# An LSTM with a residual on one Trainium2 core: TensorE's loop written out, and the preparation of its first steps laid out anew

## The chip, the cores and the metric

One core of one Trainium2 chip. The metric is device microseconds of one execution of the kernel, the median of three runs.

## The reference

The batch is 32 rows, with 128 steps and 512 features; the hidden size is 512. All is float32.

```
xz = x @ Wx + b                        # (32, 128, 2048)
for t in 0..127:
    z = xz[:, t] + h @ Wh              # Wh is 512 x 2048
    i, f, o = sigmoid(z[:, 0:512]), sigmoid(z[:, 512:1024]), sigmoid(z[:, 1024:1536])
    g = tanh(z[:, 1536:2048])
    c = f * c + i * g
    h = o * tanh(c)
    out[:, t] = x[:, t] + h
```

h starts as an input (`cond_1024`), c as zero.

## The kernel before

**Layout.** The four gates' 2048 columns are cut in four strips of 512, one for each group of 32 partitions of a PSUM buffer; a strip holds the same 128 hidden units of all four gates. A product of x or h (32 rows) with a weight takes, for one of four slices of 128 features (kc), one *group* of four matmuls of 512 columns, one for a strip, side by side in TensorE's array (`product_kc`, L245). Six PSUM buffers z0 to z5 are used in turn, one a step, and a seventh is spare.

**Three ways of multiplying.** (1) Float32, for the first steps: a step's h product, and its x product (`x32_kc`, L257), are four kc each. (2) Split: a float32 number is scaled and split into a float16 high part (ScalarE, or VectorE for Wx) and a float16 rest (VectorE, `split_lo` L667, `split_x`); high by high, high by low and low by high make 3 x 4 = 12 groups (`x_part` L265, `h_part` L279). h is split from step 6 (`N32`) on. x is float32 up to step 6 and split from step 7 (`NX32`) on. (3) Pairs: from step 24 (`TS`) on two steps' x products are made together by a scheme with seven block products instead of eight (`block_product` L292, `even_block` L317, `odd_block` L330), on sums and differences of quarters of x (`x_sums`, `xa_rest`, `xa_hi_direct`, `xa_hi_sums`) and of Wx. Those of Wx are called T: eight sums by `t_sum` (L771) in steps 5 to 12 on VectorE, their high halves by `t_half` (ScalarE, steps 12 to 19), their rests by `t_rest` (L787, VectorE, steps 13 to 20). A pair's block products are 42 groups of 256 columns, 21 of them in each step.

**Order of a step.** TensorE: h product of step t, then work that doesn't depend on h (the x product of a later step). ScalarE (`gates` L441): sigmoid and tanh in two halves, each on its half of the columns, then tanh of the transposed c (L457). VectorE (`cell`, L696): forget (L700), let in, add, transpose, and with that the new h in float32 or split (`plain_h` L750, `scaled_h` L759). TensorE waits for the first half of h, then the second. After their part of a step ScalarE and VectorE each do what is written behind it for that step, in their one order, and what is written there is in front of the next step's gates and cell.

**The filler.** Before the pairs the x product is given out by a table: `X_DUE[t]` (L56) is the count of groups that must be done by the end of step t. In steps 6 to 19 that is 10.42 a step.

**Preparation.** The scale of Wx comes from the largest magnitude (VectorE L854), that of Wh from means of ScalarE (L546), that of x from means over eight steps (`x_mean` L526, three for the first 24 steps, 13 more in steps 5 to 11, two a step). Each goes over GpSimd (L956) and a chain of small VectorE operations (`power` L653, `common_scales` L679). Wh's high half is made in eight pieces on ScalarE (`wh_half` L507: two in step 1, two in 2, three in 3, one in 4), its rest in eight on VectorE. `rescale` (L513) brings a buffer's float32 sum to the common scale.

**Start.** SyncE issues every load. The bias is one row of 2048 numbers; TensorE spreads it over the partitions by a float32 product with a column of ones (L350), ScalarE copies it out (L538) and seeds six PSUM buffers with it (`seed`, L460). TensorE opens the six buffers by products with zeros (L345), then makes 24 groups of 64 columns on the spare buffer (L356), and then the x products of steps 0 to 4 with the weights as they land: the first kc in two column halves (L367), the others whole (L260).

**Loops.** Steps 0 to 29 and 120 to 127 are written out on TensorE, ScalarE and VectorE; steps 30 to 119 are a loop of 15 turns (`Fori(LOOP0, LOOP1)`) of six steps on each of the three (L420, L612, L922).

Of the kernel before, what the change touches and what calls it, by code (L numbers as in the profile page):

```python
# [5 lines left out]
def lstm_residual_kernel(nc: bass.Bass, x0: bass.AP, xT: bass.AP, h0T: bass.AP, wx: bass.AP, wh: bass.AP,  # L6
# [24 lines left out]
    G = bias.shape[1] // NS  # L31
    HS = G // 4
    C = 2
# [3 lines left out]
    TS = 24  # L37
# [8 lines left out]
    NX32 = 7  # L46
# [10 lines left out]
    X_DUE += [X_DUE[-1] + 1042 * (t - N32 + 1) // 100 for t in range(N32, TS - 4)]  # L57
    X_DUE += [X_DUE[-1] + 7, XU * TS]
    OPEN = 24
    ZC = 64  # L60
# [8 lines left out]
    with ExitStack() as ctx:  # L69
# [36 lines left out]

        bias_row = w_lo[0][0:1, 0:2 * W].bitcast(fp32)
        ones = y[0:1, 0, 0:B]
# [15 lines left out]
        ones_set = sem("ones_set")  # L124
        bias_whole = sem("bias_whole")
        bias_spread = sem("bias_spread")
# [53 lines left out]
        w_hi_ready = [sem("wx_hi_ready"), sem("wh_hi_ready")]  # L180
        w_lo_ready = [sem("wx_lo_ready"), sem("wh_lo_ready")]
# [21 lines left out]
        def split_count(t):  # L203

            return 1 + (t - NX32 + 1) // C

# [3 lines left out]
        def _(sp):  # L210
# [11 lines left out]
            sp.dma_start(bias_row, bias).then_inc(bias_loaded, 16)  # L222
            sp.dma_start(x_by_kc[:, 0, :, :], x0[:, 0, :, :]).then_inc(x_first[0], 16)
            first_kc, loaded_kc = (v.rearrange("p (j c) -> p j c", j=NS) for v in (wx[:, 0, :], w32[0][:, 0:W]))
            sp.dma_start(loaded_kc[:, :, 0:H2], first_kc[:, :, 0:H2]).then_inc(wx_first, 16)
            sp.dma_start(loaded_kc[:, :, H2:G], first_kc[:, :, H2:G]).then_inc(w_loaded[0][0], 16)
# [17 lines left out]
        def _(pe):  # L244
# [20 lines left out]
            def x_part(t, u, first=0, count=XU):  # L265
# [3 lines left out]
                for i in range(first, first + count):  # L269
# [4 lines left out]
                    else:  # L274
                        if t == NX32:
                            pe.wait_ge(w_lo_ready[0], NP // KC * (i - 2 * KC + 1))
# [70 lines left out]
            pe.wait_ge(ones_set, 1)  # L347
            pe.wait_ge(bias_loaded, 16)
            for j in range(NS):
                mm = pe.matmul(z[U - 1][j * B:(j + 1) * B, :], ones, bias_row[:, j * G:(j + 1) * G], start=True,  # L350
                               stop=True)
            mm.then_inc(bias_whole, 1)
# [27 lines left out]
            for t in range(LOOP0 * U):  # L380
# [26 lines left out]
                else:  # L407
                    if t + AHEAD == NX32:
                        pe.wait_ge(w_hi_ready[0], NP)
# [10 lines left out]
            with pe.Fori(LOOP0, LOOP1) as it:  # L420
                for u in range(0, U, C):
                    k = it * 3 + u // C + 2 - Q0
                    h_part(it * U + u, u, None)
                    even_block(k, u)
                    h_part(it * U + u + 1, u + 1, it * 3 + u // C - Q0 + 1)
                    odd_block(k, u + 1)
# [563 lines left out]
```

## Time and profile before

| | us |
|---|---|
| median of three runs (667.89, 667.98, 671.49) | 667.98 |
| the profiled execution's own time | 668.94 |
| its span, from the first to the last instruction | 667.1 |

The profiled execution is 1.84 us longer than its span (what lies around it), and 0.96 us above the median. Times in rows are us from the span's start. PE is TensorE's matmuls, PEld its weight loads, DVE is VectorE, ACT ScalarE, POOL GpSimd, SP SyncE. A row of the timeline merges neighbours that are alike: start, time, engine, line, operation, out<-in, the shape and the count, and in brackets how long the engine was idle ahead of it and what ended that.

### The profile page before, as it was taken

The numbers are of one execution on the slowest core, as the hardware profiler recorded it, in microseconds if no ns is written. First come the engines' busy times: TensorE is split into PE (matmuls) and PEld (weight loads), VectorE is DVE, ScalarE is ACT, GpSimd is POOL, SyncE is SP. The second block draws the span as 40 slices with busy tenths as digits, with TensorE's granted clock in tenths as the row PEclk, the third lists the DMA queues.
The fourth block names the chain that finished last, engine by engine and source line by source line (L and its number), as shares of the span: only waits on it lengthen the run. The fifth ranks groups of instructions, "written<-read, shape, count | busy, mean of one in ns | idle before, by whom it ended". The sixth has DMA issues, their size and how long they took to land.

```text
span 667.1 us, 39004 instructions
## 1 busy us (share of the span) xinstructions
PE 653.9 (98%) x15992; PEld 432.4 (65%) x15992; DVE 540.9 (81%) x2462; ACT 419.5 (63%) x1475; POOL 3.6 (1%) x8
## 2 busy tenths in 40 slices
PE   9999999999999999999999999999999999999994
PEld 4334444456676777777777777777777777777762
DVE  4889789897888787888878888788887878888775
ACT  3667987666566665666656566665666656566552
POOL 0010000000000000000000000000000000000000
PEclk9999999999999999999999999999999999999999
DMA  8960000000000000000000000000000000000000
GB/s 337 411 276 10 19 18 10 19 18 12 19 21 11 16 16 16 8 16 16 8 16 16 16 8 16 16 8 16 16 9 15 16 16 8 16 16 8 18 19 17
DMA packets 14070, 25.98 MB, mean 39 GB/s; under 512 B 1473, under 2 KB 11073, under 8 KB 13121
## 3 DMA queue, kind: packets, MB, share of 16 engines
q1 hardware_dynamic: 14018, 25.25, 10.1%
q8 instruction: 38, 0.62, 0.4%
q14 instruction: 14, 0.11, 0.1%
HBM read 16.85 MB, written 8.39 MB: 38 GB/s over the span
## 4 chain that ended last, share of the span: by engine, by line
PE 88%; DVE 7%; ACT 3%; issue 1%; POOL 0%; DVEq 0%; ACTq 0%
PE z L247 49%; PE z L299 35%; PE z L260 2%; ACT x_abs L534 2%; DVE c L711 1%; PE z L367 1%; DVE c L700 1%; DVE ig L705 1%; DVE oT L733 1%; ACT ifo L446 1%; DVE wh L792 1%; DVE hT_hi L763 1%; DVE cT L716 0%; PE z L345 0%; ACT z L460 0%
## 5 line engine op out<-in xcount | busy, mean ns | idle before, releaser
L446 ACT ACTIVATE ifo<-z 128x128 f32<-128x128 f32 x256 | 71.7, 280 | 186.1 <-PE z L247 185.8
L299 PE MATMUL z<-wh,wx 128*32 128x256 f16 x4992 | 154.7, 273 | 0.0
L247 PE MATMUL z<-wh_hi,hT_hi 128*32 128x512 f16 x1952 | 148.7, 380 | 5.9 <-DVE hT_hi L763 5.9
L247 PE MATMUL z<-wh_lo,hT_hi 128*32 128x512 f16 x1952 | 148.4, 379 | 0.0
L299 PEld LDWEIGHTS z<-wh,wx 128*32 128x32 f16 x4992 | 136.2, 97 | 11.3
L700 DVE TENSOR_TENSOR c<-ifo,c 128x64 f32<-128x64 f32 x256 | 57.8, 226 | 85.3 <-ACT ifo L446 85.2
L247 PE MATMUL z<-wh_hi,hT_lo 128*32 128x512 f16 x1952 | 126.9, 379 | 0.0
L299 PE MATMUL z<-wx_hi,wx 128*32 128x256 f16 x2496 | 116.5, 273 | 0.0
L457 ACT ACTIVATE tanhcT<-cT 128x64 f32<-128x64 f32 x256 | 65.7, 257 | 37.7 <-DVE cT L716 32.7
L247 PEld LDWEIGHTS z<-wh_hi,hT_lo 128*32 128x32 f16 x1952 | 53.9, 97 | 51.5
L247 PEld LDWEIGHTS z<-wh_lo,hT_hi 128*32 128x32 f16 x1952 | 53.9, 97 | 51.5
L299 PEld LDWEIGHTS z<-wx_hi,wx 128*32 128x32 f16 x2496 | 68.6, 97 | 11.4
L247 PEld LDWEIGHTS z<-wh_hi,hT_hi 128*32 128x32 f16 x1952 | 46.4, 96 | 45.3 <-DVE hT_hi L763 13.3
L299 PE MATMUL z<-wx_lo,wx 128*32 128x256 f16 x1248 | 70.9, 273 | 0.0
L763 DVE TENSOR_TENSOR hT_hi<-tanhcT,oT 128x64 f16<-128x64 f32 x244 | 55.0, 225 | 12.8
L733 DVE STREAM_TRANSPOSE oT<-ifo 128x64 f32<-128x64 f32 x256 | 60.9, 238 | 0.0
L447 ACT ACTIVATE g<-z 128x64 f32<-128x64 f32 x256 | 59.0, 230 | 0.0
L711 DVE TENSOR_TENSOR c<-c,ig 128x64 f32<-128x64 f32 x256 | 57.8, 226 | 0.6 <-DVE c L700 0.5
L716 DVE STREAM_TRANSPOSE cT<-c 128x64 f32<-128x64 f32 x256 | 56.5, 221 | 0.0
L705 DVE TENSOR_TENSOR ig<-ifo,g 128x64 f32<-128x64 f32 x256 | 56.0, 219 | 0.0
L453 ACT ACTIVATE ifo<-ifo,scl 128x128 f32<-128x128 f32 x122 | 49.0, 402 | 4.0
L746 DVE SCALAR_TENSOR_TENSOR y<-hT,scl,x_all 128x128 f32<-128x128 f32 x121 | 41.8, 346 | 0.0
(86 smaller groups left out, 761.1 us busy)
## 6 DMA issues: line engine op xcount, KB each, us to landing
out_y<-y SPq DMA_DIRECT2D x64, 128.0 KB, 1.7
x_all<-in_xT SPq DMA_DIRECT2D x15, 512.0 KB, 16.3
wh<-in_wh SPq DMA_DIRECT2D x4, 1024.0 KB, 16.9
wx<-in_wx SPq DMA_DIRECT2D x3, 1024.0 KB, 10.2
wx<-in_wx SPq DMA_DIRECT2D x2, 512.0 KB, 4.3
x_all<-in_x SPq DMA_DIRECT2D x1, 288.0 KB, 5.0
x_all<-in_xT SPq DMA_DIRECT2D x1, 128.0 KB, 19.7
x_all<-in_x SPq DMA_DIRECT2D x1, 96.0 KB, 2.0
```

The source lines that it names most:

```text
L247: mm = pe.matmul(z[u][j * B:(j + 1) * B, :], stationary[:, cols + kc * B:cols + (kc + 1) * B], moving[:, kc * W + j * G:kc * W + (j + 1) * ...
L299: mm = pe.matmul(z[u][j * B:(j + 1) * B, part * H2:(part + 1) * H2], a[:, first + i * B:first + (i + 1) * B], b(i, j), start=False, stop=True,
L446: nc.scalar.activation(ifo_if[:, :, s], z_if[:, :, s], ACT.Sigmoid, scale=unscale).then_inc(if_ready, 1)
L447: nc.scalar.activation(g[:, s], z[u][:, 3 * HS + s.start:3 * HS + s.stop], ACT.Tanh, scale=unscale).then_inc(g_ready, 1)
L453: nc.scalar.activation(ifo[:, 2 * HS:3 * HS], ifo[:, 2 * HS:3 * HS], ACT.Copy, scale=scale).then_inc(os_ready, 1)
L457: nc.scalar.activation(tanhcT[:, s], cT[:, s], ACT.Tanh).then_inc(tanhc_ready, 1)
L700: nc.vector.tensor_tensor(c[:, s], ifo[:, HS + s.start:HS + s.stop], c[:, s], ALU.mult).then_inc(fc_ready, 1)
L705: nc.vector.tensor_tensor(ig[:, halves[k]], ifo[:, halves[k]], g[:, halves[k]], ALU.mult).then_inc(ig_ready, 1)
L711: nc.vector.tensor_tensor(c[:, halves[k]], c[:, halves[k]], ig[:, halves[k]], ALU.add).then_inc(c_ready, 1)
L716: nc.vector.transpose(cT[:, halves[k]], c[:, halves[k]]).then_inc(cT_ready, 1)
L733: nc.vector.transpose(oT[:, halves[k]], ifo[:, 2 * HS + halves[k].start:2 * HS + halves[k].stop]).then_inc(oT_ready, 1)
L763: nc.vector.tensor_tensor(hT_hi[:, s], tanhcT[:, s], oT[:, s], ALU.mult).then_inc(hi_ready, 1)
```

## The change

- TensorE's loop (L420 to L426) is gone: the written-out form of the last steps now runs from step 30. ScalarE and VectorE keep their loops.
- `TS` goes from 24 to 26: the pairs begin two steps later, and steps 24 and 25 have a split x product of their own; `X_DUE` is stretched to 10.58 groups a step in steps 6 to 21.
- `NX32` goes from 7 to 8: step 7's x product is in float32 too.
- The bias is loaded as 128 x 512 numbers, already spread; the row, the ones, the product and the copy out are gone. The two loads of Wx's first kc are issued by ScalarE.
- The work ahead of the first x products is 16 groups of 192 columns, not 24 of 64.
- Wx's last two high pieces go from VectorE to ScalarE, which makes them ahead of step 0; VectorE makes four of Wx's rests ahead of step 0, not three.
- In steps 0 to 5: the fourth mean of Wh moves behind step 0's gates; the first x mean stays in step 0 and two go to step 1; the halving of x begins with steps 8 and 9, in step 2; Wh's high pieces go 1, 3, 2, 2 to steps 1 to 4, its rests 3, 3, 2 to steps 2 to 4; there are two `rescale`, in steps 4 and 5.
- The later x means run from step 3 to 13, two a step only in 5, 7 and 9. T's high halves are in steps 11 and 13 to 19, its rests in 13 to 15, 17 to 19, 21 and 22. The second common scales are made in step 16 (before: 13), `pair_bias` in 15 (12), `pair_bias_change` in 20 (19).

```diff
@@ -28,13 +28,13 @@
-    G = bias.shape[1] // NS
+    G = bias.shape[1]
...
-    TS = 24
+    TS = 26
@@ -43,7 +43,7 @@
-    NX32 = 7
+    NX32 = 8
@@ -54,10 +54,13 @@
-    X_DUE += [X_DUE[-1] + 1042 * (t - N32 + 1) // 100 for t in range(N32, TS - 4)]
+    X_DUE += [X_DUE[-1] + 1058 * (t - N32 + 1) // 100 for t in range(N32, TS - 4)]
...
-    OPEN = 24
-    ZC = 64
+    HALVED_AT = [11, 13, 14, 15, 16, 17, 18, 19]
+    REST_AT = [13, 14, 15, 17, 18, 19, 21, 22]
+    OPEN = 16
+    ZC = 192
@@ -202,7 +200,7 @@
-            return 1 + (t - NX32 + 1) // C
+            return 1 + t // C - NX32 // C
@@ -219,11 +217,8 @@
-            sp.dma_start(bias_row, bias).then_inc(bias_loaded, 16)
+            sp.dma_start(bias_raw[:, :], bias).then_inc(bias_loaded, 16)
...
-            first_kc, loaded_kc = (v.rearrange("p (j c) -> p j c", j=NS) for v in (wx[:, 0, :], w32[0][:, 0:W]))
-            sp.dma_start(loaded_kc[:, :, 0:H2], first_kc[:, :, 0:H2]).then_inc(wx_first, 16)
-            sp.dma_start(loaded_kc[:, :, H2:G], first_kc[:, :, H2:G]).then_inc(w_loaded[0][0], 16)
@@ -272,8 +267,6 @@
-                        if t == NX32:
-                            pe.wait_ge(w_lo_ready[0], NP // KC * (i - 2 * KC + 1))
@@ -344,12 +337,6 @@
-            pe.wait_ge(ones_set, 1)
-            pe.wait_ge(bias_loaded, 16)
-            for j in range(NS):
-                mm = pe.matmul(z[U - 1][j * B:(j + 1) * B, :], ones, bias_row[:, j * G:(j + 1) * G], start=True,
-                               stop=True)
-            mm.then_inc(bias_whole, 1)
@@ -406,7 +393,9 @@
-                        pe.wait_ge(w_hi_ready[0], NP)
+                        pe.wait_ge(w_hi_ready[0], NP - 2)
+                        pe.wait_ge(wx_hi_rest, 2)
+                        pe.wait_ge(w_lo_ready[0], NP)
@@ -417,14 +406,7 @@
-            with pe.Fori(LOOP0, LOOP1) as it:
-                for u in range(0, U, C):
-                    k = it * 3 + u // C + 2 - Q0
-                    h_part(it * U + u, u, None)
-                    even_block(k, u)
-                    h_part(it * U + u + 1, u + 1, it * 3 + u // C - Q0 + 1)
-                    odd_block(k, u + 1)
-            for t in range(LOOP1 * U, T):
+            for t in range(LOOP0 * U, T):
@@ -435,6 +417,10 @@
+            first_kc, loaded_kc = (v.rearrange("p (j c) -> p j c", j=NS) for v in (wx[:, 0, :], w32[0][:, 0:W]))
+            act.dma_start(loaded_kc[:, :, 0:H2], first_kc[:, :, 0:H2]).then_inc(wx_first, 16)
+            act.dma_start(loaded_kc[:, :, H2:G], first_kc[:, :, H2:G]).then_inc(w_loaded[0][0], 16)
@@ -504,6 +490,12 @@
+            def wh_mean(kc):
+                act.wait_ge(w_loaded[1][kc], 16)
+                nc.scalar.activation(w_hi[1][:, kc * W:(kc + 1) * W], w32[1][:, kc * W:(kc + 1) * W], ACT.Abs,
+                                     scale=1.0 / W, accum_out=w_magn[1][:, kc:kc + 1]).then_inc(wh_magn_ready, 1)
@@ -534,17 +526,16 @@
-            act.wait_ge(bias_whole, 1)
-            nc.scalar.activation(bias_raw[:, :], z[U - 1][:, :], ACT.Copy).then_inc(bias_spread, 1)
-            act.wait_ge(bias_spread, 1)
+            act.wait_ge(bias_loaded, 16)
...
-            for kc in range(KC):
-                act.wait_ge(w_loaded[1][kc], 16)
-                nc.scalar.activation(w_hi[1][:, kc * W:(kc + 1) * W], w32[1][:, kc * W:(kc + 1) * W], ACT.Abs,
-                                     scale=1.0 / W, accum_out=w_magn[1][:, kc:kc + 1]).then_inc(wh_magn_ready, 1)
+            for kc in range(KC - 1):
+                wh_mean(kc)
+            act.wait_ge(w_scale_ready, 1)
+            for p in range(NP - 2, NP):
+                s = slice(p * PIECE, (p + 1) * PIECE)
+                nc.scalar.activation(w_hi[0][:, s], w32[0][:, s], ACT.Copy, scale=w_scale[0]).then_inc(wx_hi_rest, 1)
@@ -557,16 +548,14 @@
-                if t == 1:
-                    act.wait_ge(wh_magn_ready, KC)
-                    act.wait_ge(w_scale_ready, 2)
-                    wh_half(0, 2)
-                    act.wait_ge(scales_ready, 1)
-                    x_half(NX32, 1, 0)
-                elif t >= 2 and t % C == 0 and t + U < TS:
+                if t == 0:
+                    wh_mean(KC - 1)
+                if t >= 2 and t % C == 0 and t + U < TS:
...
+                if t == 4:
+                    wh_half(6, 8)
@@ -575,21 +564,28 @@
-                    for n in range(NXA):
+                    x_mean(0)
+                elif t == 1:
+                    for n in range(1, NXA):
...
+                    act.wait_ge(wh_magn_ready, KC)
+                    act.wait_ge(w_scale_ready, 2)
+                    wh_half(0, 1)
...
-                    wh_half(2, 4)
+                    wh_half(1, 4)
...
-                    wh_half(4, 7)
-                elif t == 4:
-                    wh_half(7, 8)
-                    for i in range(NX32 - N32):
-                        rescale(i)
-                if 5 <= t < 12:
-                    for n in range(NXA + 2 * (t - 5), min(NXA + 2 * (t - 4), NX)):
+                    wh_half(4, 6)
+                    x_mean(NXA)
+                elif 4 <= t < 4 + NX32 - N32:
+                    rescale(t - 4)
+                if 5 <= t < 14:
+                    first = NXA + 1 + t - 5 + min((t - 4) // 2, 3)
+                    for n in range(first, first + (2 if t in (5, 7, 9) else 1)):
...
-                if 12 <= t < 20:
-                    t_half((t - 12) % 4, (t - 12) // 4)
+                if t in HALVED_AT:
+                    n = HALVED_AT.index(t)
+                    t_half(n % 4, n // 4)
@@ -640,7 +636,6 @@
-            nc.vector.memset(ones, 1.0).then_inc(ones_set, 1)
@@ -666,7 +661,10 @@
-                dve.wait_ge(w_hi_ready[n], p + 1)
+                if n == 0 and p >= NP - 2:
+                    dve.wait_ge(wx_hi_rest, p - NP + 3)
+                else:
+                    dve.wait_ge(w_hi_ready[n], p + 1)
@@ -856,11 +854,10 @@
-            for p in range(NP):
+            for p in range(NP - 2):
...
-            dve.wait_ge(bias_spread, 1)
-            for p in range(3):
+            for p in range(4):
@@ -877,42 +874,38 @@
+                    split_lo(0, 4)
...
-                    split_lo(0, 3)
-                    weight_scale(1)
-                    split_lo(0, 4)
...
+                    weight_scale(1)
+                    split_lo(0, 6)
...
-                    split_lo(0, 6)
+                    split_lo(0, 7)
...
-                    split_x(NX32, 1, NX32 % U, 0)
-                    split_lo(0, 7)
-                elif t == 2:
-                    split_lo(1, 0)
...
-                    for p in range(2, 5):
+                    for p in range(3, 6):
...
-                elif t == 4:
-                    split_lo(1, 5)
...
-                    split_lo(1, 1)
+                    for p in range(3):
+                        split_lo(1, p)
...
-                    split_lo(1, 6)
-                    split_lo(1, 7)
+                    for p in range(6, 8):
+                        split_lo(1, p)
...
-                elif 13 <= t < 21:
-                    t_rest(t - 13)
-                if t == 12:
+                elif t == 14:
+                    x_most(1)
+                elif t == 16:
+                    common_scales(1)
+                if t in REST_AT:
+                    t_rest(REST_AT.index(t))
+                if t == 15:
...
-                    x_most(1)
-                elif t == 13:
-                    common_scales(1)
-                elif t == 19:
+                elif t == 20:
@@ -968,7 +961,7 @@
-    bias = np.asarray(L0_cond_b).reshape(4, NS, HS).transpose(1, 0, 2).reshape(1, NS * 4 * HS)
+    bias = np.asarray(L0_cond_b).reshape(4, NS, HS).transpose(1, 0, 2).reshape(NS, 1, 4 * HS)
@@ -977,7 +970,7 @@
-        "bias": bias,
+        "bias": np.broadcast_to(bias, (NS, B, 4 * HS)).reshape(P, 4 * HS),
```

## Rows read from the trace of the kernel before

**Rows 1.** The page: PE's busy time, then the chain that ended last, by engine.

```profile
PE 653.9 (98%) x15992; PEld 432.4 (65%) x15992; DVE 540.9 (81%) x2462; ACT 419.5 (63%) x1475; POOL 3.6 (1%) x8
...
PE 88%; DVE 7%; ACT 3%; issue 1%; POOL 0%; DVEq 0%; ACTq 0%
```

**Rows 2.** Timeline, PE and PEld, first 13 us: start, us, engine, line, operation, idle before.

```profile
1.32 2.75 PE L345 MATMUL z<-x_hi 128*32 128x512 f16 x24 [1.32 <-DVE x_hi L642]
...
4.00 1.93 PE L350 MATMUL z<-wx_lo,y 1*32 1x512 f32 x8
...
7.37 5.68 PE L367 MATMUL z<-wx,x_all 128*32 128x256 f32 x80
...
9.48 3.09 PEld L367 LDWEIGHTS z<-wx,x_all 128*32 128x32 f32 x56 [0.20 <-ACT z L460]
```

**Rows 3.** Timeline, ACT and DVE, from the start to step 0's gates.

```profile
6.62 3.19 ACT L460 ACTIVATE z<-bias_raw 128x512 f32<-128x512 f32 x6
...
20.12 5.39 DVE L861 TENSOR_SCALAR wx_hi<-wx,scl 128x1024 f16<-128x1024 f32 x8
...
25.43 3.67 DVE L670 SCALAR_TENSOR_TENSOR wx_lo<-wx,scl,wx_hi 128x1024 f16<-128x1024 f32 x3
...
26.47 1.91 ACT L546 ACTIVATE wh_hi<-wh 128x2048 f16<-128x2048 f32 x1 [0.52 <-DMA wh<-in_wh]
...
30.28 0.28 ACT L446 ACTIVATE ifo<-z 128x128 f32<-128x128 f32 x1 [1.81 <-PE z L247]
```

**Rows 4.** Timeline, PE: h products of steps 1, 3, 4 and 6; step 7's x.

```profile
32.60 3.62 PE L247 MATMUL z<-wh,hT 128*32 128x512 f32 x32
...
44.25 1.05 PE L247 MATMUL z<-wx_hi,x_hi 128*32 128x512 f16 x16 [0.99 <-ACT z L460]
...
46.83 3.63 PE L247 MATMUL z<-wh,hT 128*32 128x512 f32 x32
...
52.87 3.62 PE L247 MATMUL z<-wh,hT 128*32 128x512 f32 x32
...
65.00 0.62 PE L247 MATMUL z<-wh_hi,hT_hi 128*32 128x512 f16 x8
```

**Rows 5.** Timeline, ACT: two pieces of Wh's high half; one x mean.

```profile
47.77 2.17 ACT L510 ACTIVATE wh_hi<-wh,scl 128x1024 f16<-128x1024 f32 x2
...
66.62 1.06 ACT L534 ACTIVATE x_abs<-x_all 128x1024 f16<-128x1024 f32 x1
```

**Rows 6.** Timeline, steps 13 to 15 of DVE, ACT and PE; DVE in step 19.

```profile
106.22 1.28 DVE L792 SCALAR_TENSOR_TENSOR wh<-wx,scl,wh 128x1024 f16<-128x1024 f32 x1
...
107.92 0.28 ACT L446 ACTIVATE ifo<-z 128x128 f32<-128x128 f32 x1 [1.23 <-PE z L247]
...
108.70 0.23 DVE L700 TENSOR_TENSOR c<-ifo,c 128x64 f32<-128x64 f32 x1
...
110.39 0.62 PE L247 MATMUL z<-wh_hi,hT_hi 128*32 128x512 f16 x8 [0.44 <-DVE hT_hi L763]
...
137.43 0.42 DVE L847 TENSOR_TENSOR wx<-bias_raw 128x256 f32<-128x256 f32 x1
```

**Rows 7.** Chain in order of time (start, us, what): step 24, written-out steps, the loop.

```profile
155.88 2.77 PE z L247 x48
...
170.75 2.61 PE z L247 x48
...
175.65 2.61 PE z L247 x48
...
219.82 2.62 PE z L247 x48
...
224.72 2.59 PE z L247 x48
```

**Rows 8.** DMA by queue in 150 to 200 us: packets, MB, share of 16 engines.

```profile
q8 instruction: 11, 0.18, 1.4%
```

**Rows 9.** The same view, 230 to 400 us: all of its queues.

```profile
q1 hardware_dynamic: 2448, 2.23, 3.9%
```

More of the change, by code:

```diff
@@ L105, in lstm_residual_kernel @@
         spare = ctx.enter_context(nc.psum_tensor("spare", [P, G], fp32))
-        bias_row = w_lo[0][0:1, 0:2 * W].bitcast(fp32)
-        ones = y[0:1, 0, 0:B]
         x_by_kc = x_all[:, 0:NF * XC].rearrange("p (k t b) -> p k t b", k=KC, t=NF)
@@ L123, in lstm_residual_kernel @@
         x_first = [sem(f"x_first{i}") for i in range(2)]
-        ones_set = sem("ones_set")
-        bias_whole = sem("bias_whole")
-        bias_spread = sem("bias_spread")
         x_loaded = [sem(f"x_loaded{n}") for n in range(NX)]
@@ L180, in lstm_residual_kernel @@
         w_hi_ready = [sem("wx_hi_ready"), sem("wh_hi_ready")]
+        wx_hi_rest = sem("wx_hi_rest")
         w_lo_ready = [sem("wx_lo_ready"), sem("wh_lo_ready")]
```

## The prediction

> **What bounds the kernel now.** I read the page first, then the chain in order of time, then the timelines of the engines where the chain leaves TensorE. The page says that TensorE's matmuls are busy for 98% of the span and that the chain which ended last lies on TensorE for 88% and on VectorE for 7% [rows 1]. A busy TensorE need not be at its pace, so its pace comes from start times. Step 7's x product starts at 44.25 and the next h product at 46.83: 12 groups of 512 columns in 2.58 us, 0.215 us each [rows 4]. From there to the h product of step 4 are 6.04 us, so a float32 product takes 6.04 - 2.58 = 3.46 us [rows 4]. A step of the loop takes 4.88 to 4.90 us [rows 7]; less the 12 h groups that is 2.30 us for 21 groups of 256 columns. The loop has no room at all: each step lasts as long as its matmuls.
>
> Ahead of the loop it is otherwise. There three things end waits: the start (bias, half clock), the scales that step 7's x product needs, and steps in which ScalarE or VectorE has more written behind the step than fits before the next gates. The reader should see a chain on TensorE in the loop, and one that changes between ScalarE, VectorE and TensorE before it.
>
> **The matmuls that the change adds.** Step 7's x product in float32: 3.46 - 2.58 = +0.9 us. Steps 24 and 25 with split products instead of a pair: 24 x 0.215 - 2 x 2.30 = +0.6 us. So 1.5 us of work are added; whether they show depends on the idle places. The positions below contain them.
>
> **The start.** Before, TensorE opens the buffers at 1.32, six groups in 2.75 us [rows 2]. That is 0.43 us a group of 512 columns, the 1.2 GHz level, although the granted clock is printed as full there. Then come the bias product (1.93 us), its copy, the seeds from 6.62 on [rows 3] and the first x product at 7.37 [rows 2]. The 20 groups of that product need 0.215 us each, 4.3 us, at full rate; they took 5.68, their last one's length of 0.2 included, and the weight loads show the change: from 9.48 on 56 of them in 3.09 us, 14 groups at 0.22 [rows 2]. So 1.2 us were lost at half clock. Afterwards the bias comes by itself: a load of 256 KB instead of 8 KB, no product, no copy. The seeds can start some 2 us earlier, and the 16 filling groups end at 4.0 + 16 x 0.16 (192 columns at 1.2 GHz) = 6.5 us. The x products start at 6.5, if Wx's first half is there (it was by 7.37). Two ends: the clock rises as late as before, which makes the first products slower by 1.6 instead of 1.2 us and leaves 0.5 us of gain; or it has risen when they begin, since dense work now precedes them, which gives 0.9 + 1.2 = 2.1.
>
> Not all of 2.1 would come through. VectorE makes eight high pieces and three rests of Wx from 20.12 to 29.10 [rows 3], 0.67 and 1.22 us each; now six and four, 8.9 us, so it ends at 29.0 again. Step 0's gates began at 30.28 [rows 3] and VectorE follows 0.31 behind, at 30.6; it can't now before 29.0. Its part up to the h product takes 1.69 (108.70 to 110.39) [rows 6], so step 1's h product starts at 30.8 at best, not 32.60 [rows 4]: at most 1.8. On ScalarE the fourth mean of Wh (1.91, started 26.47 when its load came [rows 3]) makes room for two pieces of 1.07, ending near 28.2; hidden. The extra 0.25 MB of load delays each weight by 0.6 us at most, hidden for the same reason, and without that cover the gain shrinks by 0.6. I take the middle of 0.5 and 1.8: step 1's h product at 31.4.
>
> **Steps 1 to 5.** Two steps of float32 h and float32 x follow, 4 x 3.46 = 13.8 us, to 45.2 for step 3's h product; it was 46.83 [rows 4]. The idle 0.99 us in front of step 7's x product [rows 4] is gone, because that product no longer needs a scale, and the next to need one is step 8's at 48.7. What is late next is the scales' chain itself: x means on ScalarE until 40, GpSimd, small operations on VectorE until 43, all inside step 1, which ends barely ahead of TensorE's 45.2.
> Step 2 then has three Wh pieces on ScalarE (two took 2.17 [rows 5]) and three rests on VectorE. With output, seed and x halves of about 1.1 us, VectorE is free 4.7 us after h came and ScalarE 4.3, where the gates would be due at 3.7 and VectorE at 4.0. That step takes 4.75 + 1.69 = 6.45 us instead of 6.04: 0.4 lost. Steps 3 and 4 have their load lightened or moved behind the gates and stay at 6.04. Step 6's h product: 45.0 + 6.45 + 12.05 = 63.5, against 65.00 [rows 4]. Gain so far 1.5; ends 0.9 and 2.1.
>
> **Steps 5 to 23.** In step 5 ScalarE has a seed, the second rescale and two x means (one pitch of 1.17, its read included [rows 5]): 3.5 us, some 0.4 more than before the next gates. That step takes 5.3. Afterwards a step with 11 filling groups takes 23 x 0.2155 = 4.96, one with ten is bound by the chain gates, cell, h, at 4.90. X_DUE gives nine with 11 and six with ten in steps 7 to 21; step 22 has 7 groups and 6 short ones (4.90), step 23 has 4 and 15 short ones: 16 x 0.215 + 15 x 0.109 = 5.08. Together 5.3 + 44.6 + 29.4 + 4.9 + 5.1 = 89.3 us from step 6 to step 24. Before: 155.88 - 65.00 = 90.9 [rows 4, 7]. The difference of 1.6 is what the spreading takes away. An example is step 13, where a rest of T (106.22) is followed by the small operations of the second scales, so that step 14's cell starts at 108.70 though its gates started at 107.92, 0.47 late [rows 6]. In step 19 the rest, pair_bias_change (from 137.43) and the sums stand in one line [rows 6]. Afterwards the scales stand without a rest, in step 16, and pair_bias_change in step 20. From 106.22 to 107.92 + 0.31 there are 2.0 us for such work; the fullest lists of the new order (rest and sums 1.9; rest and xa_rest 2.0) just fit. I keep 0.3 back for lists that don't: 1.3.
>
> **The loop.** The first h product after a jump back takes 2.62, others 2.59 [rows 7]; with rounding 0.02 us a turn, 15 turns: 0.3 us gained. The ends: nothing, or 0.45. ScalarE and VectorE keep their loops, in the shadow as before.
> The Trainium skill would have it dearer: by "Runtime: NRT & Kernel Launch", section "Instruction fetch mechanics", a taken branch to a page that isn't held forces a fetch before execution goes on, and straight code is prefetched. The trace has no instruction queue at all between 230 and 400 us [rows 9], and 11 pages in 50 us of written-out code [rows 8], so the loop's body is held and the jump fetches nothing.
>
> **Sum.** 1.5 + 1.3 + 0.3 = 3.1 us. The profiled execution would go from 668.94 (span 667.1) to 665.8 (span 664.0). It stood 0.96 above the median, so the median goes from 667.98 to 664.9.
>
> **Rivals.**
> (a) The code supply, the case on the slower side. Written out, steps 30 to 119 are fetched: 11 pages in 50 us [rows 8] make about 96 in 440 us, each some 1.4% x 16 x 50 / 11 = 1.0 us of one DMA engine, where the loop fetched none [rows 9]. If TensorE waited for them, 0.032 us a page eats the whole gain and above it the kernel is slower; at 0.1 us a page it is 9.6 - 3.1 = 6.5 us slower, 674.5. Against it: the written-out steps at 170.75 and 175.65 are 4.90 apart with pages coming [rows 7, 8]. 7%.
> (b) Written-out steps keep that 4.90 where the loop has 4.88: 90 x 0.02 = 1.8 us lost and no 0.3 gained, 667.0. Against it: there ScalarE has one wait more in front of its gates, which its loop lacks and keeps lacking. 8%.
> (c) The start gives only its lower end, or step 2 and the full lists in steps 19 to 22 cost more than I set: a gain of 0.5 to 2, about 666.7. The half clock speaks for it, as nothing in the trace shows when it would rise. 20%.
> (d) The jump costs more than the h product shows, one fetched page each turn: 15 x 1.0 = 15 us more gain, 650. [rows 9] speak against it. 2%. It is what the page of the Trainium skill named above would lead to.
> (e) Full clock at once and no late list at all: a gain of 4.5 or more, 663. 5%.
> My forecast, a gain of 2 to 4.4 us, has 58%.
>
> **How the numbers follow.** The time is the forecast's, 664.9. The range goes from 662.5, past (e), to 667.8, past (b) and (c), and leaves (d), most of (a) and little of the others out. A change of 1%, 6.7 us, is about what a measurement of this kernel can tell from none. Faster by more is (d) and a sliver of (e): 0.02. Slower by more is the upper half of (a): 0.04. Within it 0.94.
>
> **What would show it.** In the new profile: the first x product at 6.5 or before and full pitch (0.22 for 256 float32 columns) from its beginning or not; step 1's h product at 31.4 (30.8 to 32.1), step 3's at 45.2, step 6's at 63.5, step 24's at 153.1; no idle time in front of step 7's x product, and a late cell in step 3; loop steps 4.88 apart without the 0.02 each sixth; some 96 more instruction pages without gaps at them. Wrong it would be if TensorE showed issue gaps in steps 30 to 119, if the first products waited for Wx, or if steps 6 to 24 took over 90 us.

## The result, and the profile after

The changed kernel takes 667.06 us (median of 20 runs, 664.98 to 667.73), beside 669.06 (667.56 to 671.54) for the kernel before, run in turn with it. The ratio is 0.9965, with a 95% interval of 0.9956 to 0.9975: 2.3 us faster (1.7 to 2.9), a third of one per cent. The profiled execution took 665.78 with a span of 664.0. The forecast was 665.8 and 664.0, and 664.9 for the median.

The page of the changed kernel answers to [rows 1]. The chain now lies on TensorE for 96%, not 88%, and VectorE's share went from 7% to 1%.

```profile
PE 652.4 (98%) x15864; PEld 427.2 (64%) x15864; DVE 537.4 (81%) x2450; ACT 420.4 (63%) x1472; POOL 4.5 (1%) x8
...
PE 96%; DVE 1%; DMA 1%; issue 0%; ACT 0%; SPq 0%; ACTq 0%; DVEq 0%
```

"DMA 1%" in the chain is new. The timeline of PE at the start shows what it is, and answers to [rows 2]:

```profile
1.32 2.75 PE L338 MATMUL z<-x_hi 128*32 128x512 f16 x24 [1.32 <-DVE x_hi L638]
3.85 2.75 PE L343 MATMUL spare<-x_hi 128*32 128x192 f16 x64
6.41 4.63 PE L354 MATMUL z<-wx,x_all 128*32 128x256 f32 x80
11.65 13.94 PE L255 MATMUL z<-wx,x_all 128*32 128x512 f32 x128 [0.61 <-DMA wx<-in_wx]
25.38 3.64 PE L242 MATMUL z<-wh,hT 128*32 128x512 f32 x32
```

The x products start at 6.41, not 7.37, and their 20 groups take 4.63, not 5.68: full pitch from the first one. Their pitch ends at 6.41 + 20 x 0.216 = 10.73. But the next weights (Wx's second kc) land at 11.65, so 0.9 us of this is given back in a wait that the profile of before doesn't have.

The positions of some h products (the same timeline) show where the time went. Those of before are in [rows 4], [rows 6] and [rows 7], or read from the same view.

| h product of step | before | after | difference |
|---|---|---|---|
| 1 | 32.60 | 31.39 | -1.2 |
| 3 | 46.83 | 45.13 | -1.7 |
| 6 | 65.00 | 63.20 | -1.8 |
| 15 | 110.39 | 107.99 | -2.4 |
| 24 | 155.88 | 152.61 | -3.3 |
| 120 | 625.17 | 621.43 | -3.7 |
| 121 | 630.05 | 626.62 | -3.4 |

Three places account for nearly all of it: 1.2 us ahead of step 1, 0.6 us in steps 1 to 5, 1.5 us in steps 6 to 23. Steps 31 to 119 bring 0.4 more. Then 0.3 goes in step 120 and 0.3 again in step 126, which leaves the 3.1 us between the two spans. Both times VectorE's timeline shows a pause in the middle of a cell, 0.32 us in which it waited for nothing that the profile shows and 0.33 behind an operation of its own:

```profile
625.29 0.24 DVE L714 STREAM_TRANSPOSE cT<-c 128x64 f32<-128x64 f32 x1
625.85 0.23 DVE L709 TENSOR_TENSOR c<-c,ig 128x64 f32<-128x64 f32 x1 [0.32 <-issue]
...
654.96 0.22 DVE L709 TENSOR_TENSOR c<-c,ig 128x64 f32<-128x64 f32 x1 [0.33 <-DVE c L698]
```

Steps 1 to 5. PE and DVE of the changed kernel around step 2, for [rows 4]:

```profile
45.13 3.64 PE L242 MATMUL z<-wh,hT 128*32 128x512 f32 x32
48.56 1.07 PE L242 MATMUL z<-wx_hi,x_hi 128*32 128x512 f16 x16
...
51.15 3.64 PE L242 MATMUL z<-wh,hT 128*32 128x512 f32 x32
```
```profile
44.20 0.23 DVE L752 TENSOR_TENSOR hT<-tanhcT,oT 128x64 f32<-128x64 f32 x1
...
45.55 3.67 DVE L668 SCALAR_TENSOR_TENSOR wh_lo<-wh,scl,wh_hi 128x1024 f16<-128x1024 f32 x3
49.14 0.23 DVE L698 TENSOR_TENSOR c<-ifo,c 128x64 f32<-128x64 f32 x1
```

The idle time in front of step 7's x product is gone. The first half of h is written by 44.43 and TensorE takes it at 45.13, so VectorE is 0.7 us ahead. That is why its three rests, behind which the next cell begins at 49.14, push nothing: this step takes 6.02.

Steps 6 to 23, for [rows 6]. Behind a T rest VectorE now has the cell next, without the small operations of the second scales:

```profile
104.22 1.28 DVE L790 SCALAR_TENSOR_TENSOR wh<-wx,scl,wh 128x1024 f16<-128x1024 f32 x1
106.22 0.23 DVE L698 TENSOR_TENSOR c<-ifo,c 128x64 f32<-128x64 f32 x1 [0.72 <-ACT ifo L432]
...
109.59 1.28 DVE L790 SCALAR_TENSOR_TENSOR wh<-wx,scl,wh 128x1024 f16<-128x1024 f32 x1
111.18 0.23 DVE L698 TENSOR_TENSOR c<-ifo,c 128x64 f32<-128x64 f32 x1 [0.31 <-ACT ifo L432]
```

In [rows 6] the cell began without a wait, late, behind the small operations. Here it waits for ScalarE in both steps, 0.72 and 0.31: nothing is late.

The loop, in the chain in order of time, for [rows 7]:

```profile
182.16 2.61 PE z L242 x48
184.77 2.29 PE z L292 x84
187.06 2.59 PE z L242 x48
...
216.35 2.59 PE z L242 x48
218.94 2.29 PE z L292 x84
221.24 2.59 PE z L242 x48
```

Each h product takes 2.59 from step 31 on. The 2.62 of [rows 7] at 219.82 is step 37's, the second behind the jump back, and not the first as the prediction has it (step 36's, at 214.93, took 2.59); here step 37's, at 216.35, takes 2.59. DMA by queue, 230 to 400 us, for [rows 9]:

```profile
q1 hardware_dynamic: 2589, 2.36, 4.2%
q8 instruction: 36, 0.59, 1.5%
```

The pages come now and nothing waits for them. Over the whole execution there are 124, where the kernel before has 38.

### The profile page after: what moved, and what is told of

Same layout as the page of the kernel before. It is cut to its first block, busy times and chain, and to the rows that moved or that the text cites. A ratio compares the mean times of both kernels' runs of the same rounds, so it can differ in the third digit from the quotient of the medians.

```text
span 664.0 us, 38403 instructions
## 1 busy us (share of the span) xinstructions
PE 652.4 (98%) x15864; PEld 427.2 (64%) x15864; DVE 537.4 (81%) x2450; ACT 420.4 (63%) x1472; POOL 4.5 (1%) x8
## 4 chain that ended last, share of the span: by engine, by line
PE 96%; DVE 1%; DMA 1%; issue 0%; ACT 0%; SPq 0%; ACTq 0%; DVEq 0%
PE z L242 58%; PE z L292 35%; PE z L255 4%; DMA wx<-in_wx 1%; DVE c L709 0%; DVE c L698 0%; DVE ig L703 0%; ACT ifo L432 0%; DVE hT_hi L761 0%; DVE oT L731 0%; DVE cT L714 0%; DVE hT L752 0%; SPq L221 0%; SPq L222 0%; SPq L220 0%
## 5 line engine op out<-in xcount | busy, mean ns | idle before, releaser
L292 PE MATMUL z<-wh,wx 128*32 128x256 f16 x4896 | 151.3, 273 | 0.0
L292 PEld LDWEIGHTS z<-wh,wx 128*32 128x32 f16 x4896 | 131.0, 97 | 13.5
L292 PE MATMUL z<-wx_hi,wx 128*32 128x256 f16 x2448 | 113.4, 273 | 0.0
L242 PEld LDWEIGHTS z<-wh_lo,hT_hi 128*32 128x32 f16 x1952 | 52.4, 97 | 52.9
L242 PEld LDWEIGHTS z<-wh_hi,hT_lo 128*32 128x32 f16 x1952 | 52.4, 97 | 52.9
L292 PEld LDWEIGHTS z<-wx_hi,wx 128*32 128x32 f16 x2448 | 65.5, 97 | 12.5
L292 PE MATMUL z<-wx_lo,wx 128*32 128x256 f16 x1224 | 68.8, 273 | 0.0
```

Of the source, the lines that this page charges most:

```text
L242: mm = pe.matmul(z[u][j * B:(j + 1) * B, :], stationary[:, cols + kc * B:cols + (kc + 1) * B], moving[:, kc * W + j * G:kc * W + (j + 1) * ...
L292: mm = pe.matmul(z[u][j * B:(j + 1) * B, part * H2:(part + 1) * H2], a[:, first + i * B:first + (i + 1) * B], b(i, j), start=False, stop=True,
```

## The experiments

Ratios are against the kernel before in the same session (median 668.6 to 668.8), over 26 to 29 runs of it and 5 to 12 of the kernel tried. "Steps 31 to 120" is the time between the h products of these two steps in the profile: 434.98 before, 434.54 after.

**The changed kernel with TensorE's loop back (e1_loop_back).**

```diff
-            for t in range(LOOP0 * U, T):
+            with pe.Fori(LOOP0, LOOP1) as it:
...
+            for t in range(LOOP1 * U, T):
```

> The changed kernel with TensorE's steps 30 to 119 as 15 loop turns again, all else as changed. Theory A (the written-out steps save 0.02 us a turn and nothing else): the h products of steps 31 and 120 are 0.3 us further apart than the changed kernel's 434.5 us, the span is 664.3. Theory B (the 0.3 us pause in step 120 of the changed kernel and the missing 0.14 us pause in step 32 hang on the code supply of the long written-out part): step 32 has its 0.14 us again and the pause in step 120 is gone, so the span is 664.1 or less. Time against the kernel before: 0.996 to 0.997 by both.

Ratio 0.9981 (0.9965 to 0.9997). Steps 31 to 120 took 434.81, 0.27 more than written out. The pause in step 120 stayed (the step took 5.18 us), and the kernel before's 0.14 us in step 32 didn't come back. So the loop costs 0.02 us a turn, and neither pause hangs on TensorE's loop. In the timelines they are VectorE's.

**The kernel before with only the loop written out (e2_loop_only).** The same edit the other way round.

> The kernel before with TensorE's loop written out, nothing else. Theory A: steps 31 to 120 take 0.3 us less than 434.98 us, the span is 666.8, the time 0.9995 of before. Rival (the fetched pages cost TensorE something): steps of 4.90 us, the span 668.6 or more.

Ratio 0.9986 (0.9975 to 0.9998), steps 31 to 120 in 434.70. The surprise is at the start, whose code is the old one:

```profile
4.00 1.44 PE L350 MATMUL z<-wx_lo,y 1*32 1x512 f32 x8
...
6.89 4.78 PE L367 MATMUL z<-wx,x_all 128*32 128x256 f32 x80 [0.57 <-ACT z L453]
11.74 1.49 PE L260 MATMUL z<-wx,x_all 128*32 128x512 f32 x12
```

The bias product took 1.44, not 1.93 [rows 2], the x products began at 6.89 and ran at full pitch. Step 0's h product came at 25.47: 1.1 earlier than in the profile of before (26.59), and 0.1 behind the changed kernel (25.38). So 1.1 of the 1.2 us at the start in the pair of profiles hang on where the clock rose in that execution of the old start, and not on its code alone. Over all profiles, the old start has a late rise twice in four (before 26.59, e10 26.24; e2 25.47, e8 25.67), and the new start in none of ten (24.90 to 25.51). Whether the new start prevents it or was lucky is not shown.

**The changed kernel with the old, sparse filling (e3_sparse_fill).**

```diff
-    OPEN = 16
-    ZC = 192
+    OPEN = 24
+    ZC = 64
```

> The changed kernel with the old filling ahead of the first x products, 24 groups of 64 columns. Theory A (the denser filling is what lets the first products run at full clock): the first x product starts near 5.6 us, its groups of 256 float32 columns are 0.43 us apart until about 9.5, and since the second kc's weights come at 11.6 anyway, 0.2 to 0.6 us of it reach step 1's h product; span 664.3. Rival (leaving out the sparse bias product did it): full pitch from the first product on, step 1's h product as in the changed kernel or earlier.

Ratio 0.9943 (0.9926 to 0.9960), 665.63 us over six runs. PE from 5 to 13 us:

```profile
5.48 2.56 PE L354 MATMUL z<-wx,x_all 128*32 128x256 f32 x40
8.66 2.37 PE L354 MATMUL z<-wx,x_all 128*32 128x256 f32 x40 [0.62 <-DMA wx<-in_wx]
11.37 1.92 PE L255 MATMUL z<-wx,x_all 128*32 128x512 f32 x16 [0.35 <-DMA wx<-in_wx]
```

Full pitch came without dense work ahead of it, which was theory A's point, and A falls. The products begin 0.9 earlier and then stand before the weights twice. The start is then bound by Wx's landing.

**The changed kernel with Wx's first kc loaded by SyncE (e4_sp_loads).**

```diff
-            act.dma_start(loaded_kc[:, :, 0:H2], first_kc[:, :, 0:H2]).then_inc(wx_first, 16)
-            act.dma_start(loaded_kc[:, :, H2:G], first_kc[:, :, H2:G]).then_inc(w_loaded[0][0], 16)
+            sp.dma_start(loaded_kc[:, :, 0:H2], first_kc[:, :, 0:H2]).then_inc(wx_first, 16)
+            sp.dma_start(loaded_kc[:, :, H2:G], first_kc[:, :, H2:G]).then_inc(w_loaded[0][0], 16)
```

> The changed kernel with the two loads of Wx's first kc issued by SyncE right behind x's first kc, as before the change. Theory A (two queues at once let later loads pass ahead of the second kc, which is why TensorE waited 1.2 us for it): the second kc's weights come near 10.7 instead of 11.65, step 0's h product starts 0.9 us earlier than 25.39, and 0.4 of it or less pass VectorE's four rests ahead of step 0; span 663.5 to 663.7. Rival (the extra 0.25 MB of bias alone makes it late): it comes at 11.5 again, span 664.0.

Ratio 0.9977 (0.9964 to 0.9990). The second kc landed at 11.2, between what the two theories had, and step 0's h product came at 24.90, 0.5 earlier, but step 1's at 31.18, only 0.2 earlier. VectorE's four rests ran from 24.71 to 29.49 and its cell followed at once: this is the cover that VectorE was forecast to be. At step 120 this kernel was 0.3 ahead of the changed one, and yet its span was 1.4 longer. PE in the last two steps:

```profile
650.63 0.62 PE L245 MATMUL z<-wh_hi,hT_hi 128*32 128x512 f16 x8 [1.40 <-DVE hT_hi L761]
...
655.90 0.61 PE L245 MATMUL z<-wh_hi,hT_hi 128*32 128x512 f16 x8 [2.50 <-DVE hT_hi L761]
656.34 0.61 PE L245 MATMUL z<-wh_lo,hT_hi 128*32 128x512 f16 x8
656.77 1.04 PE L245 MATMUL z<-wh_hi,hT_hi 128*32 128x512 f16 x8
657.59 1.08 PE L245 MATMUL z<-wh_lo,hT_hi 128*32 128x512 f16 x8
658.44 1.92 PE L245 MATMUL z<-wh_hi,hT_lo 128*32 128x512 f16 x16
```

Eight matmuls take 0.61, and from 656.8 on 1.04 to 1.08: the 1.2 GHz level. The granted clock is 0.64 from 656 to 659, where the changed kernel's profile has 1.00. With no pair left to fill, TensorE had been idle for 1.4 and 2.5 us while it waited for h. The changed kernel idles as long there, without the fall in its profiled execution.

**The changed kernel with the old lists of steps 5 to 22 (e5_old_lists), and then with `TS` = 24 too (e6_old_lists_pairs24).**

```diff
-    HALVED_AT = [11, 13, 14, 15, 16, 17, 18, 19]
-    REST_AT = [13, 14, 15, 17, 18, 19, 21, 22]
+    HALVED_AT = [12, 13, 14, 15, 16, 17, 18, 19]
+    REST_AT = [13, 14, 15, 16, 17, 18, 19, 20]
...
-    TS = 26
+    TS = 24
```

Besides these, x_most(1), common_scales(1), pair_bias and pair_bias_change go back to steps 12, 13, 12 and 19 and the x means to two a step. The last pair of lines is the second kernel's alone.

> The changed kernel with the lists of steps 5 to 22 as before the change: two x means a step in 5 to 10, T's high halves in 12 to 19, its rests in 13 to 20, second scales in 13, pair_bias in 12, pair_bias_change in 19. Theory A (the spreading is what shortens steps 6 to 24): from step 6's h product to step 24's 90.5 to 90.9 us instead of 89.41, with 5.36 in step 14 and 5.6 in step 20; span 1.1 to 1.5 us longer than the changed kernel's at the same start. Rival (the later pairs shorten them): 89.4 to 89.7.

Ratio 0.9998 (0.9981 to 1.0015). Steps 6 to 24 took 91.20 us; they take 89.41 in the changed kernel and 90.88 before. One of the waits that came back is in front of step 21's h product:

```profile
138.19 0.60 PE L242 MATMUL z<-wx_hi,x_hi 128*32 128x512 f16 x8
139.42 0.62 PE L242 MATMUL z<-wh_hi,hT_hi 128*32 128x512 f16 x8 [0.62 <-DVE hT_hi L759]
```

The lists are worth 1.8 us in the profile, and 668.87 - 667.06 = 1.8 between the medians (of different sessions): most of the whole gain.

> As e5_old_lists, and the pairs begin with step 24 again. Theory A (two more split steps are 0.56 us of matmuls that hide where TensorE waits for h anyway): from step 1's h product to step 31's within 0.2 us of e5_old_lists. Rival (they are paid for): 0.4 to 0.6 us less than e5_old_lists.

Ratio 1.0000 (0.9988 to 1.0012), step 24 at 154.44 instead of 154.39, steps 31 to 120 in 435.51. So the pairs from 26 neither gain nor lose that can be seen in the time. The forecast by positions failed for both theories: from step 1's to step 31's h product it took 157.8 us, 0.6 more than with the old lists alone and not the same or less. VectorE pauses 0.30 in the cells of steps 18, 28 and 32, and step 28 takes 5.25. In the loop it pauses some 0.1 once a turn, in the cell of the third step, which costs 0.05 a turn; the changed kernel has none of this.

**The kernel before with only the new start (e7_start_only).**

```diff
-    OPEN = 24
-    ZC = 64
+    OPEN = 16
+    ZC = 192
...
-            sp.dma_start(bias_row, bias).then_inc(bias_loaded, 16)
+            sp.dma_start(bias_raw[:, :], bias).then_inc(bias_loaded, 16)
...
-            for j in range(NS):
-                mm = pe.matmul(z[U - 1][j * B:(j + 1) * B, :], ones, bias_row[:, j * G:(j + 1) * G], start=True,
-                               stop=True)
-            mm.then_inc(bias_whole, 1)
```

The ones, the copy out and their waits go as well, and ScalarE issues Wx's first kc.

> The kernel before with the new start alone: bias loaded spread, Wx's first kc issued by ScalarE, 16 groups of 192 columns, no bias product. Theory A (the start's 1.2 us in the profiles is mostly the execution's own: the loop-only kernel, with the old start, had step 0's h product at 25.47 too): time 0.9990 to 1.0005 of before, step 0's h product at 25.1 to 25.5. Rival (the new start is worth 1.2 us): 0.9975 to 0.9985.

786.74 us, ratio 1.176 (1.174 to 1.178). Step 0's h product came at 25.39, steps 2 and 3 as before; then, from the first jump of TensorE's loop on, two of six steps took 8.5 to 9.5 us, not 4.88. Steps 31 to 120 took 549.32. There were 164 instruction pages where there had been 38. None of the theories had this, and three of the last four runs are on it.

**The kernel before with only step 7's x in float32 (e8_x7_float).**

```diff
-    NX32 = 7
+    NX32 = 8
...
-            return 1 + (t - NX32 + 1) // C
+            return 1 + t // C - NX32 // C
```

> The kernel before with step 7's x product in float32 and the first halving of x in step 2, nothing else. Theory A (it trades a wait for the scale, 0.99 us, for 0.86 us of matmuls, and frees ScalarE in step 1): from step 1's h product to step 4's 19.9 us instead of 20.27 (19.75 in the changed kernel); a second rescale in step 4 adds at most 0.3 later. Rival (the scale's chain stays the bound): 20.2 or more.

Ratio 1.0039 (1.0028 to 1.0050). Steps 1 to 3 took 19.94, not 20.27: the wait for the scale goes, 0.3 net, as theory A had it. What made this kernel slower lies elsewhere. Steps 31 to 120 took 435.75, with the same small pause once a turn as in e6, and its profiled execution (669.34) was its fastest, against a median of 671.38. What the other 2 us are is open. Its start has the old bias of 8 KB, and still TensorE waited for Wx's second kc, which landed no earlier than in the changed kernel:

```profile
11.94 13.94 PE L260 MATMUL z<-wx,x_all 128*32 128x512 f32 x128 [0.66 <-DMA wx<-in_wx]
```

**The new start with TensorE's turns written out (e9_start_written).** The kernel of e7 with the edit of e2.

> The kernel before with the new start and TensorE's turns written out, the old lists of steps 0 to 30. Theory A (the 114 us of the start alone are TensorE's loop body at another place in its code, fetched again in every turn; without the loop they go): steps 31 to 120 take 434.7 +- 0.4 again, the ratio is 0.9975 to 0.9995, within 1 us of the kernel with only the loop written out (0.9986), since the start's 1.2 us in the profile were the execution's own. Theory B (something in the new start itself, the bias or the loads, slows the turns): steps 31 to 120 stay near 549. Theory C (the start's 1.2 us are the change's): ratio 0.9960 to 0.9972.

668.53 us, ratio 0.9997 (0.9985 to 1.0009); steps 31 to 120 in 434.88. The 118 us are gone with the loop. The ratio without the new start was 0.9986, so with the old lists it brings nothing in the time. But the profile says why, and it isn't the start: step 0's h product came at 25.51, as in e2 (25.47), and the span is 1.0 longer than e2's because VectorE pauses in the middle of cells in steps 1, 7, 18 and 28, where that kernel has none of these (0.34 at 73.32, for one). So e9 doesn't tell what an execution gains where the old start would have risen late.

**The kernel before with its loop only shifted (e10_shifted_loop).**

```diff
-    OPEN = 24
-    ZC = 64
+    OPEN = 16
+    ZC = 96
```

> The kernel before with its opening filler as 16 x 4 matmuls of 96 columns instead of 24 x 4 of 64: the same columns, 32 matmuls with their weight loads fewer ahead of the loop, nothing else. Theory A (the place of the loop's body in TensorE's code decides whether it is fetched in every turn): some turns' steps take over 8 us, 31 to 120 about 549, time about 785. Theory B (the place does nothing, or this shift is not the one that matters): 31 to 120 at 435.0 +- 0.4, the ratio 0.999 to 1.001.

786.63 us, ratio 1.176 (1.173 to 1.179), steps 31 to 120 in 549.81. This edit leaves 32 matmuls of filling out, far ahead of the loop, and spreads their columns over the others. The timeline of PE at one of the jumps:

```profile
326.54 0.40 PE L299 MATMUL z<-wx_hi,wx 128*32 128x256 f16 x8
330.17 0.61 PE L247 MATMUL z<-wh_hi,hT_hi 128*32 128x512 f16 x2 [3.24 <-issue]
333.41 1.04 PE L247 MATMUL z<-wh_hi,hT_hi 128*32 128x512 f16 x6 [2.63 <-issue]
333.82 1.49 PE L247 MATMUL z<-wh_lo,hT_hi 128*32 128x512 f16 x8
```

"<-issue" says that no engine and no load was waited for. Two matmuls come, and another wait: two fetches, 3.24 and 2.63 us. Then the group of eight takes 0.85 (333.82 to 334.67) instead of 0.43, since the granted clock fell in the idle time. The windows view of the same kernel, columns as in its first line:

```profile
core 0: us, PE busy (x) PEld busy (x) DVE busy (x) ACT busy (x) POOL busy (x), PEclk, DMA share, GB/s
320.00:325.00 5.00, 5.00 (x144) 3.71 (x140) 3.90 (x18) 2.92 (x14) 0.00 (x0) 1.00 0.01 3
...
330.00:335.00 5.00, 2.20 (x18) 0.74 (x22) 0.00 (x0) 0.00 (x0) 0.00 (x0) 0.50 0.03 7
335.00:340.00 5.00, 5.00 (x122) 3.36 (x118) 1.79 (x11) 1.88 (x9) 0.00 (x0) 0.83 0.00 0
```

And its DMA by queue, 230 to 400 us:

```profile
q8 instruction: 40, 0.66, 1.7%
```

That line is missing in the kernel before [rows 9]. 164 - 38 = 126 pages more, at 14 jumps: 9 a turn; (549.81 - 434.98) / 14 = 8.2 us a turn, of which 5.9 are the two waits.

**The new start with the loop shifted back (e11_start_shifted).** The kernel of e7, but with as many matmuls ahead of the loop as the kernel before has.

```diff
-    OPEN = 16
-    ZC = 192
+    OPEN = 25
+    ZC = 124
```

> The kernel before with the new start and its loop, but the opening filler as 25 x 4 matmuls of 124 columns instead of 16 x 4 of 192, so that the matmuls ahead of the loop are as many as in the kernel before. Theory A (place in the code): the 114 us are gone, 31 to 120 at 434.9 +- 0.5, time 667 to 669. Theory B (the start's own edits): about 785 as with the start alone.

669.09 us, ratio 1.0004 (0.9991 to 1.0017), 38 pages, steps 31 to 120 in 435.24. With e10 this settles it: the place of the loop's code decides whether its body is fetched again at each jump, and nothing else of the start does. It isn't a matter of fewer or more. By the matmul records ahead of step 30 (a float32 matmul leaves two), the loop was held behind 3308 (before), 3304 (this one), 3292 (e8) and 3180 (e1), and fetched in every turn behind 3276 (e10) and 3268 (e7). Which places hold it is open.

**The changed kernel with sparse filling, and filling behind steps 125 and 126 (e12_tail_fill).**

```diff
+                for k in range({T - 3: 4, T - 2: 8}.get(t, 0)):
+                    pe.matmul(spare[0:B, :], w_hi[1][:, 0:B], w_hi[1][:, 0:G], start=True, stop=True)
```

> The changed kernel with 24 x 64 columns of opening filler and, behind the products of steps 125 and 126, 4 and 8 filler matmuls of 512 columns into the spare bank, while TensorE waits for h (1.4 and 2.5 us). Theory A (the idle ahead of the last products is what lets the granted clock fall in some executions, 1.2 to 1.6 us each): the last product takes its 1.95 us in the profile, and over all runs the median falls by 0.3 to 1.0 us against the same kernel without the tail's filler (0.9943): ratio 0.993 to 0.995, and the runs lie closer together. Theory B (the fall has another cause, or the filler gets in the way): ratio 0.9943 or above, with the last product at half clock again in some executions.

665.78 us, ratio 0.9951 (0.9936 to 0.9966); one of the nine executions took 2468.04 us, for a reason that nothing here shows, and is in neither the ratio nor the table below. Idle times in front of the last two h products shrink to 0.55 and 0.79, and the products aren't delayed. But e3, without this, has 0.9943 with an overlapping interval, so no gain is shown.

**The last step's clock over all runs.** The mean granted clock of each execution is recorded. In 9 of the 14 profiles it is 0.998 or more, and the last h product is at full rate; in those of e4, e5 and e6 it is 0.996 or 0.997, and the last h product is at half rate. (The other two are e7 and e10, whose clock falls at each jump.) Sorted by that number:

| kernel | runs at 0.998 or more: count, median us | runs below: count, median us |
|---|---|---|
| before (the sessions of e1 to e12) | 70, 668.6 | 14, 669.9 |
| after | 7, 665.8 | 13, 667.3 |
| loop back (e1) | 3, 666.2 | 9, 667.7 |
| loop only (e2) | 12, 668.0 | 0 |
| old lists (e5) | 5, 667.6 | 7, 669.0 |
| sparse filling (e3) | 6, 665.6 | 0 |
| sparse and tail filling (e12) | 8, 665.8 | 0 |

That every execution below 0.998 ends at half clock is inferred from the three profiles; a late rise at the start could lie under it too. Taken so, in like executions the change is worth 668.6 - 665.8 = 2.8 us, and it falls into the half-clock ending more often, 13 of 20 against 14 of 84, at 1.3 to 1.5 us each, which takes some of that back. What makes one kernel fall into it more often is open: sparse filling goes with none here in 26 runs (e2, e3, e12), but the kernel before has it too, with 14, and e8 with 8 of 11.

## Why the prediction was right, and where it wasn't

The forecast span (664.0) and time (665.8) are those of the profiled execution, and the median lies in the range. Some of this agreement is luck: the parts came to 3.7 us in the profiles, not 3.1, with 1.1 of that from the late rise of the clock in the old profile, and pauses of VectorE that the prediction doesn't have took 0.6 back. The median itself was forecast at 664.9 and came at 667.06. Half of that miss is the base: 667.98 was the median of three runs, and over 20 it is 669.06. By the medians the gain is 2.0 us, by the ratio 2.3, which lies where the forecast (2 to 4.4) and rival (c) (0.5 to 2, 666.7) meet.

- **The start and steps 1 to 5, 1.5 us.** The profiles differ by 1.8 (63.20 against 65.00), but only some 0.7 doesn't hang on the clock's rise: with the same old start, e2's step 6 came at 63.85. The step that failed is "So 1.2 us were lost at half clock". It took one execution's clock for a property of the old start, where two profiles of four have it. The text weighed a late rise only for the new code. (The sum also starts from 45.0 for step 3, where the text before it has 45.2; measured 45.13.)
- **The extra load "hidden".** Wx's second kc bound the start, 0.9 us in the profile. That the larger bias load is why isn't shown: in e8, with the small one, the same weights landed at 11.94, later than 11.65, and the profile of before only had no wait for them because its products were late themselves. Step 1's h product was forecast at 31.4 and came at 31.39, but as the middle of a range, with VectorE named as its bound; VectorE's cell still waited 0.33 for ScalarE there. Only in e4, with earlier weights, did VectorE bind.
- **Steps 2 and 3.** The wait in front of step 7's x product went as forecast (e8: 0.3 net of the 0.9 of added work). "0.4 lost" in step 2 didn't happen: VectorE's list took the 4.7 us that were forecast (44.43 to 49.14), but h was written 0.7 before TensorE took it, and not barely ahead. From step 6's h product to step 7's it took 5.16, not 5.3.
- **Steps 6 to 23, 1.3 us after a reserve of 0.3.** Forecast 89.3, measured 89.41, before 90.88; the old lists put back cost 1.8 (e5). This step was right, by counting what stands between a T rest and the next cell, and the reserve was hardly needed.
- **The loop, 0.02 a turn.** e1 and e2 have 0.27 and 0.28 us in the profile. Right in size; the place was read one step off. VectorE's pauses, 0.14 gone from step 32 and 0.3 new in each of steps 120 and 126, weren't foreseen.
- **The timed pair gives 2.3, not 3.1.** 1.1 of the 3.1 was the late rise in the old profile, so the change earned 2.0 besides in the profiles: 0.7 ahead of step 6, 1.5 in the lists, 0.4 in steps 31 to 119, less 0.6 in steps 120 and 126. How often the late rise comes in timed executions, and so what the start adds to that, is open.

Of the rivals, (a) fell: 86 more pages (forecast 96), no issue gap at any of them, steps at 4.88. (b) fell with it. (c) was near, with 666.7, and had the right idea of the start. (d) had 2%, and for the kernel before that was right, as nothing was fetched in its loop [rows 9]. But as a mechanism it exists, and it is dearer than the 1 us a turn that (d) set: 8.2 us. The loop of before stood in a place where it stayed held, and 32 matmuls fewer ahead of it end that (128 fewer, in e1, don't). The rule that stood beside (d), of the Trainium skill's "Runtime: NRT & Kernel Launch", section "Instruction fetch mechanics", says that a taken branch to a target outside a window of two pages stalls for a fetch. e7 and e10 agree that it stalls, with 9 pages and 8.2 us a turn. The kernel before, e1 and e11 don't: their body is about six pages long (86 more pages when 14 more turns are fetched) and jumps back without one. Here the measurement decides: a body longer than two pages can be held, and in another place isn't.

## What to carry to other kernels

A long loop body on TensorE can be free at one place in the code and cost 8 us a turn at another. So after any edit ahead of a loop, compare the instruction queue's pages and the "issue" waits at the jump, or write the turns out, which here cost nothing and no longer depends on the place. When the main gain comes from engines off the chain, count what each has written between one step's part and the next: moving single operations of 1.3 us to steps with room gave most of the gain. And don't subtract a stretch seen in one profile (a half clock, a landing) as if the code caused it, without a second execution of the same code.

## What the runs showed of the hardware

- The same start code had TensorE at the 2.4 GHz level some 5 us into one execution (e2) and some 9 us into another [rows 2], by its matmuls' pitch: 1.1 us at step 0's h product.
- After idle times of 2.1 to 2.5 us ahead of the last h product, the granted clock fell to half in three profiles (e4, e5, e6: 0.64 from 656 to 659 us in e4), and stayed at 1.00 in the changed kernel's behind the same 2.5. By the mean clocks above one kernel has both, 1.3 to 1.5 us apart.
- TensorE's fetch waits were 3.24 and 2.63 us at a jump, and the clock was at half right after them.
- A loop body of about six instruction pages was held over 14 jumps in four kernels and fetched again at each, 9 pages a turn, in two others, by its place in the code.
- VectorE pauses 0.16 to 0.34 us in the middle of a cell without a wait for another engine, at different steps (1, 7, 18, 28, 32, 120, 126) in kernels whose code ahead of them differs, and in e6 and e8 about 0.1 once in each turn of its loop. What causes this was not tested.
